# A two-layer attention and MoE kernel: head loaded in pieces, MoE weights split in place, roots by one power instruction a tile, queries normalised inside the exponential

## The chip, the cores and the metric

One Trainium2 chip, all 8 cores, one program on each. The four sequences of 256 tokens are divided so that each core computes 128 output rows of one sequence, and reads the other 128 rows of the same sequence for its attention keys. Nothing is exchanged between cores. The metric is the device time in microseconds of the slowest core; lower is better.

## The reference

The input x is (4, 256, 256) in fp32. Each of four blocks adds its result for the layer-normalised x to x:

- L0 attention: RMS norm, `h @ w_qkv` into queries, keys and values of 16 heads of 16; an RMS norm of each head's query and key over its 16 elements with scales `q_scale` and `k_scale`; rotation by position; a window of 64 keys; softmax; the attended values through `w_o`. The same probabilities, times a decay and a gate, weigh the keys, and their sum goes through a memory MLP (1024 wide) whose sigmoid scales the attention. Then RMS norm and a gated FFN (682 wide).
- L0 FFN: a shared MLP, and one expert matrix times the sum of a softmax over the two largest routing logits.
- L1 attention: latent attention with 16 heads of 128. The products of its weight matrices (`W_UQ` with `W_UK`, `W_UV` with `W_O`) are formed inside the kernel, head by head ("fuse").
- L1 MoE: 16 experts of 176 hidden columns, six chosen per token by softmax weights, and a shared expert that is handled as two more. The kernel computes all 18 units for every token and multiplies by weights that are zero where an expert isn't chosen.

## The kernel before

The kernel is written engine by engine: one function each for TensorE (`tensor`), ScalarE (`scalar`), VectorE (`vector`), GpSimd/POOL (`gpsimd`) and the sync queue SP (`sync`). Each issues its instructions in the order written, and waits on named semaphores (`at("name", ...)`) that the producer raises (`mark`). There is no scheduler: the order is the program text.

**Tiles.** Tokens are two tiles of 128 partitions, t = 0 (the core's own) and t = 1. Everything up to the latents of L1 runs for both tiles; from there for tile 0 alone.

**Transfers.** SP issues every DMA. First the two tiles of x, the early small operands (identity, norm weights), `w_qkv` (832 KB), the rest of the small operands (mask included), `w_wo`, then four fuse pieces of 1158 KB, the memory and FFN weights, small ones and `w_moe0`. `moe1` waits until bacc is done and the fuse weights are free, `moe2` until the FFN weights are free, since they take their places in SBUF.

**Head** (lines 359 to 394, 798 to 811, 1058 to 1153). TensorE runs nine matmuls of ones to warm up, turns the normalised tiles (`turn`), and projects each into a 512-column and a 320-column PSUM bank (line 370). ScalarE squares the 512 columns of queries and keys (L807) and copies them to SBUF (L808). VectorE sums the squares of each head (`squares`), then forms the rotation (`sines`, `cosines`, `rotated`). The reciprocal root of the 32 sums per token is found by a bit trick and three Newton steps: on POOL for tile 0, on VectorE, woven between other work, for tile 1. `normed` multiplies queries and keys by it into Q2. TensorE turns Q2 (`turn_heads`, L382), between the first products of the L1 fusion (`fuse_qk` L341, `fuse_vo` L354), and `score_pair` (L408, L415) computes the scores, with the mask laid down first by an identity matmul in bf16.

**Attention.** The queries carry a negative sign, so that VectorE's minimum (`least`, L1169) over the scores is the bias of ScalarE's exponential with scale -1 (`exps`, L854). TensorE turns the probabilities and weighs values and keys (`turn_probs`, `weigh`); POOL prepares a rearranged copy VKX.

**POOL** computes, besides these, `bacc` (a sum over 16 heads of a bias times the output weights, lines 1456 and 1459), and the one-column reciprocal root of each norm by a power instruction (`rsqrt`, L1411), for which the engines ahead wait.

**MoE** (lines 729 to 784). Units 0 and 1 (`WHOLE`) multiply in fp32 (L736). For units 2 to 17 the weights are split into two fp32r halves, high and low, 128x704 each (`split`, lines 285 and 287), into seven pairs of buffers, and TensorE adds three products (L743). POOL makes seven splits ahead of the last norm's root, six more behind it, and VectorE three, between its MoE products. `moe_turn` and `moe_sum` (L754, L763) turn the hidden columns and sum them through the second matrices.

## Time and profile before

| | |
|---|---|
| median of 3 runs | 158.04 us (157.09 to 158.41) |
| profiled execution, its own time | 157.79 us |
| its span on the slowest core (core 6) | 156.0 us |
| spans of the eight cores | 154.1 to 156.0 us |
| TensorE busy (matmul) | 143.9 us, 92% of the span |
| VectorE, ScalarE, POOL busy | 81.6, 68.4, 70.8 us |
| the chain that ended last | 76% TensorE, 9% VectorE, 5% ScalarE, 5% DMA |
| DMA | 22.3 MB, mean 143 GB/s |

The time of an execution is longer than its span by what lies around it, 1.8 us here. Busy time says how long instructions of an engine were under way; a matmul counts until its modelled end. "L763" is line 763 of the kernel.

### The profile page before, as it was taken

To read this page: it belongs to the slowest core of one execution; us is meant where nothing else is said; L and a number is where in the kernel's file an instruction comes from. 1 tells how busy PE (TensorE), PEld (TensorE's weight loads), DVE (VectorE), ACT (ScalarE), POOL (GpSimd) and SP (SyncE) were. 2 spreads that over 40 slices of the span, in tenths; PEclk is the share of its full clock that TensorE was granted. 3 is DMA by queue.
4 is the path that set the end of the run, shared out by engine and by line. 5 is a ranking of instruction groups with operands and counts; after the bars stand their busy time and mean duration, and the time that the engine had idled before them with its cause. 6 is when DMAs were issued, how large, how long until landed. Compare 5 with 4: busy or idle time off the path is not lost.

```text
span 156.0 us, 3075 instructions; the slowest of 8 cores (154.1 to 156.0 us)
## 1 busy us (share of the span) xinstructions
PE 143.9 (92%) x1165; PEld 120.1 (77%) x1165; DVE 81.6 (52%) x241; ACT 68.4 (44%) x211; POOL 70.8 (45%) x98
## 2 busy tenths in 40 slices
PE   7469996999999999999999898899988999999992
PEld 7335665667889998999988895677757799999971
DVE  1634899636734162625166549555715679842211
ACT  3214663699872131311125554677650642233330
POOL 1801899699950040301011309999501069997000
PEclk9956999999999999999999999999999999999999
DMA  5999999999957960000029992800000000000000
GB/s 79 231 296 290 337 323 355 333 311 340 328 209 258 286 275 0 0 4 0 0 71 316 271 362 95 303 4 2 0 0 0 4 0 0 0 4 0 0 0 34
DMA packets 4622, 22.31 MB, mean 143 GB/s; under 512 B 640, under 2 KB 1152, under 8 KB 2944
## 3 DMA queue, kind: packets, MB, share of 16 engines
q1 hardware_dynamic: 4608, 22.13, 44.3%
q8 instruction: 9, 0.15, 0.3%
q14 instruction: 5, 0.04, 0.1%
HBM read 21.99 MB, written 0.13 MB: 142 GB/s over the span
## 4 chain that ended last, share of the span: by engine, by line
PE 76%; DVE 9%; ACT 5%; DMA 5%; issue 2%; SPq 1%; POOL 0%; ACTq 0%
PE ps L743 10%; PE ps L528 7%; PE ps L763 7%; PE ps L370 5%; PE ps L465 5%; DMA w_qkv<-in_w 5%; PE ps L473 4%; PE ps L537 3%; PE ps L685 3%; PE ps L691 3%; PE ps L415 3%; PE ps L664 3%; PE ps L650 3%; PE ps L628 2%; PE ps L424 2%
## 5 line engine op out<-in xcount | busy, mean ns | idle before, releaser
L1411 POOL TENSOR_TENSOR rs<-ve,negh 128x1 f32<-128x1 f32 x11 | 6.6, 607 | 48.6 <-DVE ve L1041 27.0
L1005 ACT ACTIVATE SG<-ps 128x176 f32<-128x176 f32 x18 | 5.7, 317 | 16.1 <-PE ps L743 16.0
L763 PE MATMUL ps<-fuse_place,QT 128*128 128x256 f32 (+1 forms) x50 | 12.2, 381 | 0.1
L1459 POOL TENSOR_TENSOR bacc<-bacc,btmp 128x256 f32<-128x256 f32 x15 | 11.3, 753 | 1.3
L1398 DVE SCALAR_TENSOR_TENSOR rope_place<-SG,cw,ps 128x176 f32<-128x176 f32 x16 | 6.1, 393 | 10.8 <-ACT SG L1005 10.8
L528 PEld LDWEIGHTS ps<-HT,mlp_place 128*128 128x128 f32 x96 | 11.0, 192 | 0.1
L528 PE MATMUL ps<-HT,mlp_place 128*128 128x128 f32 x96 | 11.0, 275 | 0.0
L370 PE MATMUL ps<-w_qkv,HT 128*128 128x512 f32 (+1 forms) x16 | 8.5, 706 | 2.3 <-DMA w_qkv<-in_w 2.3
L972 ACT ACTIVATE P<-ps,l1m 128x256 f32<-128x256 f32 x16 | 7.4, 469 | 6.7 <-DVE l1m L1330 6.6
L763 PEld LDWEIGHTS ps<-fuse_place,QT 128*128 128x128 f32 (+1 forms) x50 | 9.0, 190 | 1.4 <-ACT QT L1020 0.5
L854 ACT ACTIVATE P<-ps,mx 128x128 f32<-128x128 f32 x32 | 9.5, 437 | 1.0 <-DVE mx L1169 1.0
L370 PEld LDWEIGHTS ps<-w_qkv,HT 128*128 128x128 f32 x16 | 4.2, 268 | 6.4 <-issue 3.6
L1456 POOL TENSOR_SCALAR btmp<-fuse_place 128x256 f32<-128x256 f32 x15 | 8.1, 538 | 0.2
L1169 DVE TENSOR_REDUCE mx<-ps 128x4 f32<-128x512 f32 x8 | 5.2, 686 | 5.2 <-PE ps L415 5.2
L465 PE MATMUL ps<-MEMT,mlp_place 128*128 128x128 f32 x64 | 7.7, 277 | 0.1
L465 PEld LDWEIGHTS ps<-MEMT,mlp_place 128*128 128x128 f32 x64 | 7.5, 192 | 0.3 <-ACT MEMT L873 0.2
L341 PEld LDWEIGHTS ps<-fuse_place 128*128 128x128 f32 (+1 forms) x64 | 6.0, 165 | 0.5 <-issue 0.4
L341 PE MATMUL ps<-fuse_place 128*128 128x65 f32 (+1 forms) x64 | 6.2, 245 | 0.0
L664 PE MATMUL ps<-SM,P 128*128 128x128 f32 x32 | 4.9, 277 | 1.0 <-ACT P L972 1.0
L1326 DVE TENSOR_REDUCE l1m<-ps 128x2 f32<-128x512 f32 x8 | 5.4, 678 | 0.7 <-PE ps L650 0.7
L691 PE MATMUL ps<-NTW,UT 128*128 128x256 f32 x16 | 5.1, 398 | 0.7 <-DVE UT L1342 0.7
L861 ACT COPY PTd<-ps 128x512 f32<-128x512 f32 x8 | 5.2, 650 | 1.2 <-PE ps L424 1.2
(264 smaller groups left out, 390.3 us busy)
## 6 DMA issues: line engine op xcount, KB each, us to landing
fuse_place<-in_w SPq DMA_DIRECT2D x4, 1158.0 KB, 16.0
mlp_place<-in_w SPq DMA_DIRECT2D x4, 1056.0 KB, 13.3
mlp_place<-in_w SPq DMA_DIRECT2D x3, 768.0 KB, 27.8
mlp_place<-in_w SPq DMA_DIRECT2D x4, 512.0 KB, 22.8
fuse_place<-in_w SPq DMA_DIRECT2D x2, 1024.0 KB, 11.5
fuse_place<-in_w SPq DMA_DIRECT2D x1, 1152.0 KB, 5.5
w_moe<-in_w SPq DMA_DIRECT2D x1, 1056.0 KB, 18.3
fuse_place<-in_w SPq DMA_DIRECT2D x1, 1056.0 KB, 6.6
```

The source lines that it names most:

```text
L341: p = x.matmul(bank[fuse_bank[j]][0:QROWS[k], k * 130 + i * 65:k * 130 + i * 65 + 65], uq[:, k * 128:k * 128 + QROWS[k]], uk, start=True, ...
L370: p = x.matmul(bank[b][:, 0:n], HT[:, k, t * 128:t * 128 + 128], W["qkv"][:, k * 832 + o:k * 832 + o + n], start=k == 0, stop=k == 1)
L465: p = x.matmul(bank[2 + s][:, i * 128:i * 128 + 128], mem_w(j, k), MEMT[:, k, t * 128:t * 128 + 128], start=k == 0, stop=k == 1)
L528: p = x.matmul(bank[b + which][:, i * 128:i * 128 + 128], ffn_w(j, which, k), HT[:, k, t * 128:t * 128 + 128], start=k == 0, stop=k == 1)
L664: p = x.transpose(bank[4 + j % 2][:, s * 128:s * 128 + 128], PB[j % 3][:, i, kc * 128:kc * 128 + 128], ident)
L691: x.matmul(bank[2][:, 0:256], UT[j % 2][:, :], NTW[:, j, :], start=False, stop=j == 7, skip_group_check=True).then_inc(*mark("l1o", j))
L743: p = x.matmul(b, HTP[i][:, k, :], part(u)[j][:, k * 2 * EXP_HID:(k + 1) * 2 * EXP_HID], start=k == 0 and n == 0, stop=k == 1 and n == 2)
L763: p = x.matmul(bank[2][:, 0:256], HMT[g % 2][0:n, i * 128:i * 128 + 128], moe_down(c)[0:n, :], start=c == 0, stop=c == MOE_CHUNKS - 1, ski ...
L854: p = x.activation(P[u % 3][:, i, :], bank[u % 4][:, i * KEYS:(i + 1) * KEYS], ACT.Exp, bias=mx[:, u, i:i + 1], scale=-1.0)
L972: p = x.activation(PB[j % 3][:, i, :], bank[l1_score_bank[j % 3]][:, i * 256:i * 256 + 256], ACT.Exp, bias=l1m[:, j, 4 + i:5 + i], scale=- ...
L1456: x.tensor_scalar(to[:, :], wo, bv, 1.0, ALU.mult, ALU.mult).then_inc(*mark("bt"))
L1459: x.tensor_tensor(bacc[:, :], bacc[:, :], to[:, :], ALU.add).then_inc(*mark("bt"))
```

## The change

- Head: the small operands come in three transfers, the early ones before tile 1 of x, the rotation tables and scales after the first piece of `w_qkv`, the mask and later biases after the third fuse piece. `w_qkv` comes in two pieces, queries and keys (512 columns of each half) and then values and gate. `w_wo` moves behind the fuse pieces. Eleven warm-ups run first and six more after the first turning; tile 1 is turned after the first projection.
- The copy of the projections is gone; the rotation reads PSUM. The roots of the 32 sums are one power instruction of 128x32 a tile, on POOL. Queries aren't normalised: `rotated` writes them to Q2 directly, and the reciprocal root enters as the scale column of the exponential, and as a factor of its bias, which is now minus the maximum (`most` takes the place of `least`, with one more small instruction). Keys are normalised as before. The gate's factor `gq` is computed by ScalarE; the normalised inputs XN are computed between the attention's maxima.
- MoE: all 18 units are split, all by POOL. The low half is written over the raw weights; the high halves have 14 places. Units 0 to 2 are split after bacc, 3 to 5 between the roots of the second norm, 6 to 13 after the latents and before the last norm's root, 14 to 17 after the routing weights. TensorE takes the three products of a unit in the order high-high, high-low (both halves of the input dimension), then low-high.

```diff
-WHOLE = 2
-SPLIT_BEFORE = 7
-VECTOR_SPLITS = (9, 12, 15)
-WARM_UP = 9
+HIGH_SLOTS = 14
+WARM_UP = (11, 6)
...
-PIECES = [("qkv", 2 * (3 * D + GATE_HID)), ("wo", 2 * D)]
+PIECES = [("qkv", 2 * (3 * D + GATE_HID))]
 PIECES += [(f"fuse{i}", 4 * FUSE_N) for i in range(4)]
+PIECES += [("wo", 2 * D)]
...
-    fuse_place = sb("fuse_place", [128, HEADS * FUSE_N])
-    mlp_place = sb("mlp_place", [128, 8 * 512 + 6 * 768])
+    raw = ExitStack()
+    fuse_place = sb("fuse_place", [128, HEADS * FUSE_N], of=raw)
+    mlp_place = sb("mlp_place", [128, 8 * 512 + 6 * 768], of=raw)
+    moe0_place = sb("moe0_place", [128, MOE_N], of=raw)
+    raw.close()
+    fuse_low = sb("fuse_low", [128, HEADS * FUSE_N], R32)
+    mlp_low = sb("mlp_low", [128, 8 * 512 + 6 * 768], R32)
+    moe0_low = sb("moe0_low", [128, MOE_N], R32)
...
+    HIGH = [sb(f"high{i}", [128, 4 * EXP_HID], R32) for i in range(6)]
     QH = sb("QH", [128, L1H // 2, 2, TILE], R32)
-    SPLITS = 7
-    PARTS = [[sb(f"part{i}{n}", [128, 4 * EXP_HID], R32) for n in ("hi", "lo")] for i in range(SPLITS)]
+    HIGH += [sb(f"high{i}", [128, 4 * EXP_HID], R32) for i in range(6, HIGH_SLOTS)]
...
-        return PARTS[(u - WHOLE) % SPLITS]
...
+        return HIGH[u % HIGH_SLOTS][:, :], unit_low(u)
+    def unit_low(u):
+        low, o = (moe0_low, 0) if u < 3 else (fuse_low, 0) if u < 6 else (mlp_low, (u // 3 - 2) * MOE_N)
+        return low[:, o + u % 3 * 4 * EXP_HID:o + (u % 3 + 1) * 4 * EXP_HID]
...
-        for _ in range(WARM_UP):
-            x.matmul(bank[7][:, 0:128], ones[:, :], ones[:, :], start=True, stop=True)
+        def keep_warm(n):
+            for _ in range(n):
+                x.matmul(bank[0][:, 0:128], ones[:, :], ones[:, :], start=True, stop=True)
+        keep_warm(WARM_UP[0])
         e.wait_ge(*at("sm"))
-        for t in range(NT):
-            turn(0, t)
-        e.wait_ge(*at("w_qkv"))
-        for t in range(NT):
+        turn(0, 0)
+        keep_warm(WARM_UP[1])
...
+        def project(t, o, n, b):
             turned(0, t)
-            for o, n, b in ((0, 512, 2 * t), (512, 320, 2 * t + 1)):
-                for k in range(2):
-                    p = x.matmul(bank[b][:, 0:n], HT[:, k, t * 128:t * 128 + 128], W["qkv"][:, k * 832 + o:k * 832 + o + n],
-                                 start=k == 0, stop=k == 1)
-                p.then_inc(*mark("proj", t, b % 2))
+            for k in range(2):
+                p = x.matmul(bank[b][:, 0:n], HT[:, k, t * 128:t * 128 + 128], W["qkv"][:, k * 832 + o:k * 832 + o + n],
+                             start=k == 0, stop=k == 1)
+            p.then_inc(*mark("proj", t, b % 2))
+        e.wait_ge(*at("w_qk"))
+        project(0, 0, QK_N, 0)
+        turn(0, 1)
+        e.wait_ge(*at("w_vg"))
+        project(0, QK_N, D + GATE_HID, 1)
+        project(1, 0, QK_N, 2)
+        project(1, QK_N, D + GATE_HID, 3)
         def turn_heads(t):
...
-            if u < WHOLE:
+            e.wait_ge(*at("split", u))
+            for n, (i, j) in enumerate(((0, 0), (0, 1), (1, 0))):
+                if i:
+                    e.wait_ge(*at("htlo"))
+                else:
+                    e.wait_ge(*at("hthi"))
                 for k in range(2):
-                    p = x.matmul(b, HT[:, k, 0:128], moe_w(u, k), start=k == 0, stop=k == 1)
-            else:
-                e.wait_ge(*at("htlo"))
-                e.wait_ge(*at("split", u))
-                for k in range(2):
-                    for n, (i, j) in enumerate(((0, 0), (0, 1), (1, 0))):
-                        p = x.matmul(b, HTP[i][:, k, :], part(u)[j][:, k * 2 * EXP_HID:(k + 1) * 2 * EXP_HID],
-                                     start=k == 0 and n == 0, stop=k == 1 and n == 2)
+                    p = x.matmul(b, HTP[i][:, k, :], part(u)[j][:, k * 2 * EXP_HID:(k + 1) * 2 * EXP_HID],
+                                 start=k == 0 and n == 0, stop=k == 1 and n == 2)
...
-        e.wait_ge(*at("sm2"))
-        x.activation(MB[:, :, :].rearrange("p t k -> p (t k)"), small("mask"), ACT.Copy, scale=-1.0).then_inc(*mark("maskb"))
-        for t in range(NT):
-            pa, pv = bank[2 * t], bank[2 * t + 1]
...
+        def squared(t):
             e.wait_ge(*at("proj", t, 0))
-            x.activation(SQ[t][:, :], pa[:, :], ACT.Square).then_inc(*mark("sq", t))
-            x.copy(QKf[t][:, :], pa[:, :]).then_inc(*mark("qkf", t))
+            x.activation(SQ[t][:, :], bank[2 * t][:, :], ACT.Square).then_inc(*mark("sq", t))
...
+        squared(0)
+        turn_copy(0, 1, small("nw")[:, 0:1])
+        values(0)
+        squared(1)
+        values(1)
...
+        e.wait_ge(*at("sm3"))
+        x.copy(MB[:, :, :].rearrange("p t k -> p (t k)"), small("mask")).then_inc(*mark("maskb"))
         heads_turned(1)
         fuse(5)
+        dk = small("dk")
+        e.wait_ge(*at("gt"))
         for t in range(NT):
-            e.wait_ge(*at("gq"))
-            e.wait_ge(*at("q2", t))
+            x.activation(gq[:, t:t + 1], gt[:, t:t + 1], ACT.Identity, bias=dk[:, t:t + 1], scale=dk[:, t:t + 1]).then_inc(
+                *mark("gq", t))
+        for t in range(NT):
+            e.wait_ge(*at("gq", t))
+            e.wait_ge(*at("k2", t))
             x.activation(VK[t][:, :, 16:32], Q2[t][:, 16:32, 0:16], ACT.Copy, scale=gq[:, t:t + 1]).then_inc(*mark("vk", t))
...
-            e.wait_ge(*at("least", u))
...
-                p = x.activation(P[u % 3][:, i, :], bank[u % 4][:, i * KEYS:(i + 1) * KEYS], ACT.Exp, bias=mx[:, u, i:i + 1], scale=-1.0)
+                h = 4 * i + score_unit(u)[1]
+                p = x.activation(P[u % 3][:, i, :], bank[u % 4][:, i * KEYS:(i + 1) * KEYS], ACT.Exp, bias=mb[:, u, i:i + 1],
+                                 scale=rq[:, score_unit(u)[0], h:h + 1])
...
-        for t in range(NT):
+            if t:
+                e.wait_ge(*at("sm"))
+                turn_copy(0, 0, small("nw")[:, 1:2])
             normalize(0, t)
-        for t in range(NT):
-            turn_copy(0, t, small("nw")[:, 1:2])
...
-        for t in range(NT):
+        e.wait_ge(*now("tab"))
+        turn_copy(0, 1, small("nw")[:, 1:2])
+        def inputs_normed(t):
             e.wait_ge(*at("rs", 5, t))
             x.tensor_scalar(XN[:, t, :], X[:, t, :], mv[:, 0, t, 0:1], rs[:, 5, t:t + 1], ALU.subtract, ALU.mult).then_inc(*mark("xn", t))
-        e.wait_ge(*now("tab"))
...
-            e.wait_ge(*at("ss", t))
-            x.tensor_scalar(hs[:, t, :], ss[:, t, :], -0.5, None, ALU.mult)
-            x.tensor_scalar(rq[:, t, :].bitcast(I32), ss[:, t, :].bitcast(I32), -0.5, RSQRT_BITS, ALU.mult, ALU.add).then_inc(
-                *mark("rq0", t))
...
-            e.wait_ge(*at("qkf", t))
-            q4 = QKf[t][:, :].rearrange("p (s h d) -> p s h d", s=2, d=16)
+            q4 = bank[2 * t].rearrange("p (s h d) -> p s h d", s=2, d=16)
...
         def rotated(t):
             e.wait_ge(*at("sin", t))
             e.wait_ge(*at("cos", t))
-            x.tensor_tensor(QC_[t][:, :], QC_[t][:, :], SQ[t][:, :], ALU.add).then_inc(*mark("rot", t))
+            e.wait_ge(*at("q2z"))
+            x.tensor_tensor(Q2[t][:, 0:16, 0:16], QC_[t][:, 0:256].rearrange("p (h d) -> p h d", d=16),
+                            SQ[t][:, 0:256].rearrange("p (h d) -> p h d", d=16), ALU.add).then_inc(*mark("q2", t))
+            x.tensor_tensor(QC_[t][:, 256:512], QC_[t][:, 256:512], SQ[t][:, 256:512], ALU.add).then_inc(*mark("rot", t))
         def gate(t):
...
-            e.wait_ge(*at("q2z"))
-            x.tensor_tensor(Q2[t][:, :, 0:16], QC_[t][:, :].rearrange("p (h d) -> p h d", d=16),
-                            rq[:, t, :].unsqueeze(2).to_broadcast([128, 32, 16]), ALU.mult).then_inc(*mark("q2", t))
+            x.tensor_tensor(Q2[t][:, 16:32, 0:16], QC_[t][:, 256:512].rearrange("p (h d) -> p h d", d=16),
+                            rq[:, t, 16:32].unsqueeze(2).to_broadcast([128, 16, 16]), ALU.mult).then_inc(*mark("k2", t))
...
+        normed(0)
         squares(1)
-        between = iter((lambda: sines(1), lambda: cosines(1), lambda: gate(0), lambda: normed(0), lambda: rotated(1), lambda: gate(1)))
-        e.wait_ge(*at("rq0", 1))
-        for i in range(3):
-            x.tensor_tensor(nt[:, 1, :], rq[:, 1, :], rq[:, 1, :], ALU.mult).then_inc(*mark("dv"))
-            step = now("dv")
-            next(between)()
-            e.wait_ge(*step)
-            x.tensor_tensor(nt[:, 1, :], nt[:, 1, :], hs[:, 1, :], ALU.mult).then_inc(*mark("dv"))
-            step = now("dv")
-            next(between)()
-            e.wait_ge(*step)
-            x.scalar_tensor_tensor(out=rq[:, 1, :], in0=nt[:, 1, :], scalar=1.5, in1=rq[:, 1, :], op0=ALU.add, op1=ALU.mult).then_inc(
-                *mark("rqV", 1))
-            S.value["rq", 1] = at("rqV", 1)
-            e.wait_ge(*at("rq", 1))
+        sines(1)
+        gate(0)
+        cosines(1)
+        rotated(1)
         normed(1)
+        gate(1)
...
-        e.wait_ge(*at("gt"))
-        x.scalar_tensor_tensor(out=gq[:, :], in0=gt[:, :], scalar=1.0, in1=small("dk"), op0=ALU.add, op1=ALU.mult).then_inc(*mark("gq"))
-        def least(u):
+        def most(u):
             e.wait_ge(*at("score", u // 2))
-            x.tensor_reduce(mx[:, u, :], bank[u % 4].rearrange("p (i n) -> p i n", i=4), AX_X, ALU.min).then_inc(*mark("least", u))
+            t, r = score_unit(u)
+            x.tensor_reduce(mx[:, u, :], bank[u % 4].rearrange("p (i n) -> p i n", i=4), AX_X, ALU.max).then_inc(*mark("dv"))
+            e.wait_ge(*now("dv"))
+            x.scalar_tensor_tensor(out=mb[:, u, :], in0=mx[:, u, :], scalar=-1.0,
+                                   in1=rq[:, t, 0:16].rearrange("p (f g) -> p f g", g=4)[:, :, r], op0=ALU.mult,
+                                   op1=ALU.mult).then_inc(*mark("most", u))
...
-            least(u)
+            most(u)
         weighed(0)
         weighed(1)
-        least(6)
+        most(6)
         weighed(2)
-        least(7)
+        inputs_normed(0)
+        most(7)
         weighed(3)
+        inputs_normed(1)
         weighed(4)
...
         x.tensor_tensor(X1[:, 0, :], X[:, 0, :], bank[2][:, 0:256], ALU.add).then_inc(*mark("st"))
...
     def gpsimd(x):
         e = Waits(x)
+        def split(u):
+            e.wait_ge(*at(f"w_moe{u // 3}"))
+            if u >= HIGH_SLOTS:
+                e.wait_ge(*at("moeg", u - HIGH_SLOTS))
+            high, low = part(u)
+            x.tensor_scalar(high, unit_w(u), 1.0, 0.0, ALU.mult, ALU.add).then_inc(*mark("high"))
+            e.wait_ge(*now("high"))
+            x.tensor_tensor(low, unit_w(u), high.bitcast(F32), ALU.subtract).then_inc(*mark("split", u))
...
-        for t in range(1):
-            e.wait_ge(*at("rq0", t))
-            for i in range(3):
-                x.tensor_tensor(nt[:, t, :], rq[:, t, :], rq[:, t, :], ALU.mult).then_inc(*mark("nt"))
-                e.wait_ge(*now("nt"))
-                x.tensor_tensor(nt[:, t, :], nt[:, t, :], hs[:, t, :], ALU.mult).then_inc(*mark("nt"))
-                e.wait_ge(*now("nt"))
-                x.tensor_scalar(nt[:, t, :], nt[:, t, :], 1.5, None, ALU.add).then_inc(*mark("nt"))
...
+        for t in range(NT):
+            e.wait_ge(*at("ss", t))
+            x.tensor_tensor(rq[:, t, :], ss[:, t, :], negh[:, :].to_broadcast([128, 32]), ALU.pow).then_inc(*mark("rq", t))
...
+        e.wait_ge(*at("tqk", 1, 0))
+        e.wait_ge(*at("vk", 1))
+        for u in range(3):
+            split(u)
         for t in range(NT):
             rsqrt(1, t)
             e.wait_ge(*at("x1", t))
             x.tensor_tensor(X[:, t, :], X[:, t, :], X1[:, t, :], ALU.add).then_inc(*mark("xs", t))
+            e.wait_ge(*at("weigh", 7))
+            for u in ((3, 4), (5,))[t]:
+                split(u)
...
+        e.wait_ge(*at("sm3"))
...
-        units = [u for u in range(WHOLE, UNITS) if u not in VECTOR_SPLITS]
-        for u in units[:SPLIT_BEFORE]:
-            split(e, x, "splitP", u)
+        for u in range(6, HIGH_SLOTS):
+            split(u)
         rsqrt(4, 0)
-        for u in units[SPLIT_BEFORE:]:
-            split(e, x, "splitP", u)
+        e.wait_ge(*at("cw"))
+        for u in range(HIGH_SLOTS, UNITS):
+            split(u)
...
-        for t in range(NT):
-            x_.dma_start(X[:, t, :], xv[:, t, :]).then_inc(*mark(f"xin{t}", by=16))
+        x_.dma_start(X[:, 0, :], xv[:, 0, :]).then_inc(*mark("xin0", by=16))
         x_.dma_start(SM[:, 0:SM_EARLY], sm[:, 0:SM_EARLY]).then_inc(*mark("sm", by=16))
-        x_.dma_start(W["qkv"], w[128 * W_OFF["qkv"]:128 * (W_OFF["qkv"] + SIZE["qkv"])].rearrange("(p n) -> p n", p=128)).then_inc(
-            *mark("w_qkv", by=16))
-        x_.dma_start(SM[:, SM_EARLY:SM_N], sm[:, SM_EARLY:SM_N]).then_inc(*mark("sm2", by=16))
+        x_.dma_start(X[:, 1, :], xv[:, 1, :]).then_inc(*mark("xin1", by=16))
+        qkv = w[128 * W_OFF["qkv"]:128 * (W_OFF["qkv"] + SIZE["qkv"])].rearrange("(p k n) -> p k n", p=128, k=2)
+        qkv_to = W["qkv"].rearrange("p (k n) -> p k n", k=2)
+        x_.dma_start(qkv_to[:, :, 0:QK_N], qkv[:, :, 0:QK_N]).then_inc(*mark("w_qk", by=16))
+        x_.dma_start(SM[:, SM_EARLY:SM_LATE], sm[:, SM_EARLY:SM_LATE]).then_inc(*mark("sm2", by=16))
+        x_.dma_start(qkv_to[:, :, QK_N:], qkv[:, :, QK_N:]).then_inc(*mark("w_vg", by=16))
...
+            if name == "fuse2":
+                x_.dma_start(SM[:, SM_LATE:SM_N], sm[:, SM_LATE:SM_N]).then_inc(*mark("sm3", by=16))
```

## Rows read from the trace of the kernel before

**Rows 1.** The list of cores: span, mean granted TensorE clock.
```profile
core 6: 156.0 us, clock 0.978
core 7: 154.2 us, clock 1.000
```

**Rows 2.** Line 408, cores 6, then 7: ns minimum/median/maximum, first and last start in us.
```profile
L408 PE MATMUL ps<-MB,identb x8: 376/379/389, 28.2 to 37.3; 128*128 128x512 bf16 x8
...
L408 PE MATMUL ps<-MB,identb x8: 376/379/389, 26.5 to 35.6; 128*128 128x512 bf16 x8
```

**Rows 3.** Windows: us; busy PE, PEld, DVE, ACT, POOL; clock; DMA share; GB/s.
```profile
1.00:4.86 3.86, 3.85 (x18) 3.66 (x18) 1.32 (x6) 1.29 (x2) 0.56 (x1) 1.00 0.82 123
4.86:9.16 4.30, 0.85 (x6) 0.41 (x5) 1.67 (x7) 0.75 (x3) 2.82 (x8) 0.84 0.93 250
9.16:16.65 7.49, 7.49 (x13) 3.79 (x14) 4.08 (x16) 1.98 (x5) 1.44 (x4) 0.64 0.97 307
16.65:28.16 11.51, 9.74 (x84) 7.34 (x83) 10.97 (x31) 7.17 (x32) 10.34 (x20) 1.00 0.98 337
28.16:43.41 15.25, 15.13 (x272) 11.12 (x272) 8.70 (x26) 13.56 (x48) 13.18 (x23) 1.00 1.02 330
43.41:58.41 15.00, 14.99 (x130) 13.92 (x131) 5.86 (x19) 5.69 (x10) 3.33 (x5) 1.00 0.74 254
```

**Rows 4.** The chain that ended last: start us, length us, what.
```profile
2.09 7.03 DMA w_qkv<-in_w
...
28.16 0.59 PE ps L408 x2
...
58.41 0.22 PE ps L321 x2
...
121.37 2.46 PE ps L736 x8
...
127.18 1.94 PE ps L743 x12
```

**Rows 5.** Timeline of TensorE and its weight loads: start us, us, what.
```profile
1.01 3.85 PE L361 MATMUL ps<-ones 128*128 128x128 f32 x18 [1.01 <-POOL ones L1414]
...
10.17 0.34 PEld L370 LDWEIGHTS ps<-w_qkv,HT 128*128 128x128 f32 x1 [0.52 <-issue]
11.03 0.34 PEld L370 LDWEIGHTS ps<-w_qkv,HT 128*128 128x128 f32 x1 [0.52 <-issue]
```

**Rows 6.** Groups of VectorE, 13 to 29 us: count, busy us, mean ns, idle before.
```profile
L1129 DVE TENSOR_TENSOR Q<-rope_place,rq 128x512 f32<-128x512 f32 x2 | 2.4, 1176 | 0.1
L1103 DVE TENSOR_TENSOR rope_place<-rope_place,ST 128x256 f32<-128x256 f32 x4 | 1.6, 452 | 0.0
...
L1089 DVE TENSOR_REDUCE ss<-rope_place 128x32 f32<-128x512 f32 x2 | 1.4, 686 | 2.6 <-ACT rope_place L807 2.6
...
L1158 DVE COPY KT<-ps 128x512 f32<-128x512 f32 x2 | 1.4, 675 | 0.0
```

**Rows 7.** Groups of POOL over the whole span, the same columns.
```profile
L1459 POOL TENSOR_TENSOR bacc<-bacc,btmp 128x256 f32<-128x256 f32 x15 | 11.3, 753 | 1.3
...
L1411 POOL TENSOR_TENSOR rs<-ve,negh 128x1 f32<-128x1 f32 x11 | 6.6, 607 | 48.6 <-DVE ve L1041 27.0 <-DVE ve L1219 17.8 <-DVE ve L1063 3.7
...
L287 POOL TENSOR_TENSOR part3lo<-fuse_place,part3hi 128x704 fp32r<-128x704 f32 x1 | 1.7, 1677 | 0.1
...
L1431 POOL TENSOR_TENSOR nt<-nt,hs 128x32 f32<-128x32 f32 x3 | 0.9, 292 | 0.2
```

**Rows 8.** Windows of one microsecond, columns as in rows 3.
```profile
4.00:5.00 1.00, 0.86 (x6) 0.67 (x5) 0.71 (x4) 0.30 (x1) 0.56 (x1) 1.00 1.02 158
45.00:46.00 1.00, 1.00 (x22) 0.84 (x20) 0.00 (x0) 0.65 (x2) 0.10 (x1) 1.00 0.30 127
```

**Rows 9.** Timeline of POOL: start us, us, what, idle before it and releaser.
```profile
44.37 0.73 POOL L1459 TENSOR_TENSOR bacc<-bacc,btmp 128x256 f32<-128x256 f32 x1
56.51 1.03 POOL L1411 TENSOR_TENSOR rs<-ve,negh 128x1 f32<-128x1 f32 x1 [11.41 <-DVE ve L1219]
```

48 lines of the change are left out of this document (17 added, 31 removed).

## The prediction, made before the change was run

> **What bounds the kernel now.** The list of cores comes first: the slowest core's span is 156.0 us, the fastest's 154.2 [rows 1]. The instruction that opens the first attention's scores (line 408) starts at 28.2 on the one and 26.5 on the other [rows 2]. The spans differ by 1.8, and what follows that instruction takes 127.8 and 127.7 us. A microsecond gained ahead of the scores is thus one gained at the end, unless something behind takes it back.
>
> Behind it TensorE has hardly any holes: it is busy for 15.1 of 15.25 us in the stretch from 28.16 and for 15.0 of 15.0 from 43.41, and in the MoE stage the groups of the chain follow each other without a wait, as at 127.18 [rows 3, 4]. Ahead of it the matmul clock is granted at 0.64 of full from 9.16 to 16.65, and TensorE has 1.8 us of holes from 16.65 to 28.16 [rows 3]. The chain of waits says what those are: weights w_qkv until 9.11, then projections, ScalarE's squares, a VectorE chain that ends with the normalising multiply of tile 1, then the turned heads and the scores at 28.16 [rows 4]. The head is what the change must shorten; the rest is mainly moved work.
>
> **The projections.** They run half their time at the lower clock (1.2 GHz), after a stretch in which TensorE was busy for only 0.85 of 4.3 us [rows 3, 5]. The weight loads of the 512-column records stand 0.86 us apart there [rows 5], so at the full clock a record takes 0.43. Now 17 warm-ups surround the first turning instead of 9 before it. At the 3.85 us that 9 take from 1.01 [rows 5], 11 last until 5.7; six more, 1.4 to 2.6 us, fill the time to about 8. I take the full clock for the projections.
>
> The first piece of weights ends 320 KB earlier in the queue than w_qkv did. At 307 GB/s [rows 3] that is 1.05 us, less 0.2 for shorter rows: 8.2 instead of 9.1 (bounds 7.0 and 9.1). Four records of 0.43 put queries and keys of tile 0 at 9.9, ScalarE's square (0.60) at 10.5, and the first sums of squares (0.69 and 0.2, waits included) at 11.5. The second half of the projections, at full clock, ends by 14.5 and is not what is waited for.
>
> **VectorE's chain** [rows 6]. Removed are the copy of the projections by ScalarE (0.58 each, beside other work), nine Newton instructions of tile 1 (0.9 + 1.1 + 0.6 us, in part between others), the half and the bit trick (0.4 a tile), and the 512-wide multiply of 1.18 a tile becomes 256 wide, 0.6. The sum written in two halves costs 0.75 for 0.69, two instructions for one. Reading PSUM instead of SBUF costs nothing that I can see beyond 0.05 each. Let P be the duration of the 32-column power instruction on POOL. The keys of tile 1 are normalised at 11.5 + P + 0.6 (keys of tile 0) + 0.95 (sums of tile 1) + the longer of 3.0 (sines 0.9, gate 0.65, cosines 0.7, sum 0.75) and P, + 0.6, so at 16.65 + P up to P = 3.0 and at 13.65 + 2P beyond.
>
> **P itself** isn't in the trace. The same instruction one column wide takes 607 ns. A product takes 292 ns at 32 columns and 753 at 256 [rows 7], so 2.06 ns a column and 226 ns fixed; the power has 0.38 us more. If all of that is fixed, P = 0.607 + 31 x 0.002 = 0.67 us. If all is paid per column, P = 0.23 + 32 x 0.38 = 12.4 us. The nearest row is the power itself, where the first column holds a fixed part and a filled-up pipeline in unknown shares; for the product the first column costs 110 times a later one. I take P between 2 and 4 us, 0.05 to 0.11 us a column. It is the choice that decides the case.
>
> **The transfers as a floor.** Through the third fuse piece 5255 KB were ordered before. By the rates of the stretches (475 KB to 4.86, then 250, 307 and 337 GB/s) [rows 3] they had moved by 20.8; w_qkv, 1154 KB in order, landed when 1550 had moved, 1.3 us behind, so fuse2 landed near 21.9. In the first microseconds rows of 528 to 1024 bytes move at 158 GB/s with the engines full [rows 8], against 307 for the 6.6 KB rows of w_qkv. Over 16 engines that is 85 ns for a row of 0.84 KB and 347 for one of 6.6 KB: 47 ns a row and 0.045 ns a byte. By this the new pieces ahead of fuse0 (256 rows of 2 KB, 128 of 0.66, 256 of 1.28) take 4.5 us where w_qkv, the small operands and w_wo took 5.35. So fuse2 lands at 21.05 and the mask, 1.2 us behind, at 22.25. The skill, "DMA: Bandwidth & Descriptors", section Specifications, puts the smallest transfer at line rate at 512 bytes; by it only the 543 KB fewer would count, 1.6 us, and the scores would start at 23.3. The rows here contradict that, and I go by them.
>
> TensorE then has fuse_qk(4) from 21.05 (0.8), the heads of tile 1 turned (1.09) at 22.95, and VectorE copies the keys (0.68 [rows 6] and 0.41) until 24.05. ScalarE's mask copy (0.42) and its copy of the turned queries (0.58) end at 23.3; the wait for the mask stands ahead of the latter and of fuse(5), and only those two are queued behind it. Scores start at **24.1**, 4.05 us earlier, as long as the keys are ready by 21.85, so for P up to 4.1. Beyond, the start is 15.9 + 2P.
>
> **Behind the scores.** Each maximum gets a small product behind it, 0.2 us and a wait. Only the first stands on the path, since VectorE is busy 8.7 of 15.25 us there [rows 3]: +0.25. Moving the normalised inputs there (0.8 us) hides the same way; without that cover they would cost 0.8. The scale by a column in the exponentials I price at nothing: they already take a bias column. The gate's factor moved to ScalarE is two small instructions of 0.2 us in the queue ahead of vk, which is needed 5 us later.
>
> **The splits.** All move to POOL, at 0.78 + 1.68 us each [rows 7]. VectorE loses three (near 9 us), in the stage where TensorE never waits [rows 4]: no gain. Units 0 to 2 now come after bacc, which ends at 45.1 [rows 9], and after w_moe0. Transfers run dry at 45.4 [rows 8]; 512 more rows at 47 ns over 16 engines make it up to 46.9. Three splits take 7.5 us: POOL is free at 52.9 to 54.4. Behind them waits the root for the second norm, whose input comes at 56.42 - 3.8 = 52.6. Root 0.55 (the 1.03 at 56.51 [rows 9] is the longest of eleven), product on ScalarE 0.51 and the gaps: 54.05 to 55.55. TensorE asks for it at 58.41 - 3.8 = 54.6 [rows 4, 9]. Loss between nothing and 0.95; I take 0.4. Units 3 and 4 (5 us) stand ahead of the next root, with the input 8 us behind the first: covered. Unit 5 has the 7 us before the third root. Units 6 to 13 take 20.1 us from the latents near 90 and end by 110.5, against a root asked for near 115. The last four start after the routing near 120 and take 10 to 13 us; TensorE gets to them 20 us after it starts on the experts. The wait for the routing holds nothing else on POOL.
>
> In the MoE stage two units as whole fp32 take 2.46 us, two as three products 1.94 [rows 4]: -0.5. The low half of the input is ready while the first four products run.
>
> **Sum.** -4.05 + 0.25 + 0.4 - 0.5 = -3.9 us, from the profiled execution's 157.79 us to 153.9. That execution lies 0.25 below the median of 158.04, so I say **154.0**.
>
> **Rivals.** (a) *The power instruction is paid per column.* VectorE's normalising of tile 0 waits for it, and tile 1's squares are queued behind that, so it counts twice: from P = 4.1 the gain shrinks, at P = 6.1 the scores start where they do now, and beyond it the kernel is slower. P = 9 gives 33.9, so +5.75 + 0.25 - 0.5 = 163.3 us; P = 12.4 gives 170. For it: 0.38 us for one column leaves room for anything, and nothing in the trace excludes it. Against: no other POOL row grows like that, and POOL's later work (bacc 24 us after the roots) would still just be in time, so there is no second loss. 0.16 for P over 6.1; 0.12 for 4.1 to 6.1, about 155.5.
>
> (b) *The splits take the gain back.* Beside busy VectorE, splits last 3.3 us (1.06 and 2.21 at 135.1). Three of them from 46.9 free POOL at 56.8, and the norm's turning starts at 57.95 instead of 54.6: the head's gain is gone but for 0.45, and the time is 156.85. For: POOL goes straight from bacc to the splits. Against: VectorE is 39% busy in that stretch [rows 3]. 0.09.
>
> (c) *The head doesn't get warm, or the piece comes no sooner.* With records of 0.86 us from 8.2, the squares of tile 1 come at 18.1 and with P = 4 the scores at 25.9, so 157.79 - 2.25 + 0.25 - 0.5 = 155.3 us. 0.08.
>
> (d) The forecast: 0.55.
>
> The skill, "GPSIMD Engine Reference", section 3.1, gives a two-input elementwise loop 2.6 cycles an element at 1.2 GHz; an estimate from that page for 32 columns is 0.07 us over the fixed part, which is P's lower end, and then the scores start at 24.1 too. The product's 2.06 ns a column agrees with it; for the power no run here shows it.
>
> **Range and chances.** The range goes from the floor at line rate with no loss to the splits (0.8 and 0.4 below the forecast, and 0.4 for an earlier first piece), 152.4, through (b), (c) and the mild half of (a) to 158.8; what is left out is most of (a) beyond 6.1 and a little below. This kernel's measurement can tell about 1%, 1.6 us, from no change. Faster by more: 0.53 of (d), 0.06 of (c), 0.09 of (a)'s mild half, 0.02 of (b), so 0.70. Within: 0.14. Slower: 0.16.
>
> **What would show it.** The width price: POOL's power row at 128x32 and VectorE's wait ahead of the keys' product. The floor: line 408's successor at 24 to 25, and whether the wait before it is for the keys, the mask or fuse2. The clock: 1.00 in the projections. The splits: TensorE's wait at the turning of the second norm, now zero, 0.4 to 1 if I am right. The MoE stage 0.5 us shorter. A POOL row over 6 us makes the prediction wrong; so would an unchanged start of the scores.

## The result and the profile after

The changed kernel takes 164.3 us (162.0 to 164.6) where the kernel before takes 158.04: 1.037 times as long, 95% interval 1.032 to 1.042. The forecast was 154.0, in a range up to 158.8. It was wrong in sign, by 10 us. Some executions of every kernel here run with a granted clock near 0.83 on two or more cores and then take 173 to 180 us, the kernel before included (175 to 177); such times are set beside no others.

The list of cores (span, mean granted TensorE clock), cores 3 and 6, to be set beside [rows 1]:

```profile
core 3: 162.3 us, clock 0.947
...
core 6: 156.3 us, clock 1.000
```

Before, the slowest core had 156.0 and a core at clock 1.000 had 154.2. So there are two losses: about 2.1 us on a core whose clock stays up, and up to 6.0 more on the six whose clock doesn't. The page of core 3 shows where the second lies (busy tenths of TensorE, then its clock in tenths, in 40 slices of 4.06 us), and TensorE's waits between 18 and 62 us give what stands ahead of it:

```profile
PE   7999849999959999999999899799998899999993
...
PEclk9999995558996999999999999999999999999999
```

```profile
PE ps L390 <- DVE Q L1148: 2.0, 1, 2.0
PE ps L459 <- DVE AM L1193: 1.6, 1, 1.6
```

TensorE waits 2.0 us for the normalised keys of tile 1 and runs at half clock, the 1.2 GHz level, right behind. The six cores that lose the clock wait 1.9 to 2.5 us there, the two that keep it 1.2 and 1.6. On core 3 the second wait, for VectorE's products AM until 47.0, is followed by another fall, 0.58 from 48 to 52 us. The stretches of cores 6 and 3 behind that wait (columns as in rows 3):

```profile
24.60:28.00 3.40, 2.35 (x43) 1.55 (x42) 1.61 (x5) 2.93 (x14) 3.23 (x6) 1.00 1.01 370
28.00:44.00 16.00, 13.42 (x234) 9.87 (x234) 11.70 (x34) 15.13 (x42) 14.63 (x25) 1.00 1.00 327
...
24.60:28.00 3.40, 3.37 (x18) 2.37 (x22) 2.18 (x7) 2.50 (x14) 3.15 (x6) 0.50 1.00 341
28.00:44.00 16.00, 16.00 (x226) 11.23 (x226) 8.76 (x22) 12.59 (x34) 14.72 (x26) 0.70 1.01 333
```

What TensorE waited for is in the chain that ended last, core 6, answering to [rows 4]:

```profile
2.09 5.05 DMA w_qkv<-in_w
7.18 1.98 PE ps L370 x4
9.85 0.69 DVE ss L1111
10.82 5.44 POOL rq L1451
16.78 0.61 DVE ss L1111
17.67 5.43 POOL rq L1451
23.20 0.64 DVE Q L1148
...
26.23 0.59 PE ps L416 x2
...
59.22 0.22 PE ps L319 x2
...
122.20 5.02 PE ps L749 x30
```

The power instruction takes 5.4 us, twice on the path, as one follows the other. Scores start at 26.2, against 28.2 on the same core before [rows 2]: the head gains 1.9 us, not 4.05. From there to the turning of the second norm it took 30.25 us before (28.16 to 58.41 [rows 4]) and takes 32.99 now. ScalarE bounds that stretch (15.13 of 16.00 busy), and its exponentials have become longer (ns minimum/median/maximum; the same instruction before had 361/442/518):

```profile
L873 ACT ACTIVATE P<-ps,mb,rq x32: 450/560/692, 28.9 to 43.1; 128x128 f32<-128x128 f32 x32
```

From the second norm to the MoE it is 63.0 us, as before, and from there to the end 34.1 for 34.6. Core 6 thus ends 0.3 us later than it did, and it had run its projections at clock 0.64 before. Core 7 had kept its clock before and started its scores at 26.5: against it the head has gained 0.3 us and the whole is 2.1 longer. The cores that lose the clock come later still.

### The profile page after: what moved, and what is told of

It reads as the page before. It is cut to its first block, busy times and chain, and to the rows that moved or that the text cites. A ratio compares the mean times of both kernels' runs of the same rounds, so it can differ in the third digit from the quotient of the medians.

```text
span 162.3 us, 3109 instructions; the slowest of 8 cores (156.3 to 162.3 us)
## 1 busy us (share of the span) xinstructions
PE 151.1 (93%) x1185; PEld 127.4 (79%) x1185; DVE 73.8 (46%) x231; ACT 71.1 (44%) x211; POOL 86.5 (53%) x98
## 4 chain that ended last, share of the span: by engine, by line
PE 79%; DVE 8%; POOL 7%; ACT 3%; issue 2%; ACTq 0%; DVEq 0%; POOLq 0%
PE ps L749 11%; POOL rq L1451 7%; PE ps L536 7%; PE ps L769 7%; PE ps L473 5%; PE ps L481 4%; PE ps L360 4%; PE ps L423 4%; PE ps L545 3%; PE ps L693 3%; PE ps L699 3%; PE ps L432 3%; PE ps L672 3%; PE ps L658 2%; PE ps L636 2%; PE ps L445 2%
## 5 line engine op out<-in xcount | busy, mean ns | idle before, releaser
L1430 POOL TENSOR_TENSOR mlp_low<-mlp_place,high 128x704 fp32r<-128x704 f32 x12 | 20.3, 1688 | 1.0
L1428 POOL TENSOR_SCALAR high<-mlp_place 128x704 fp32r<-128x704 f32 x12 | 9.4, 781 | 9.7 <-PE ps L615 5.3
L873 ACT ACTIVATE P<-ps,mb,rq 128x128 f32<-128x128 f32 x32 | 12.1, 478 | 2.3 <-DVE mb L1179 2.3
L1451 POOL TENSOR_TENSOR rq<-ss,negh 128x32 f32<-128x32 f32 x2 | 10.8, 5425 | 4.2 <-DVE ss L1113 4.2
L749 PE MATMUL ps<-high,HThi 128*128 128x352 f32 x36 | 10.0, 358 | 0.0
L473 PE MATMUL ps<-MEMT,mlp_place 128*128 128x128 f32 x64 | 8.9, 301 | 0.0
L749 PE MATMUL ps<-high,HTlo 128*128 128x352 f32 x36 | 8.8, 323 | 0.0
L473 PEld LDWEIGHTS ps<-MEMT,mlp_place 128*128 128x128 f32 x64 | 8.6, 216 | 0.1
L360 PE MATMUL ps<-ones 128*128 128x128 f32 x34 | 6.9, 388 | 1.0 <-POOL ones L1437 1.0
L360 PEld LDWEIGHTS ps<-ones 128*128 128x128 f32 x34 | 6.6, 300 | 1.0 <-POOL ones L1437 1.0
## 6 DMA issues: line engine op xcount, KB each, us to landing
mlp_place<-in_w SPq DMA_DIRECT2D x4, 1056.0 KB, 12.4
```

The source lines that it names most:

```text
L360: x.matmul(bank[0][:, 0:128], ones[:, :], ones[:, :], start=True, stop=True)
L473: p = x.matmul(bank[2 + s][:, i * 128:i * 128 + 128], mem_w(j, k), MEMT[:, k, t * 128:t * 128 + 128], start=k == 0, stop=k == 1)
L749: p = x.matmul(b, HTP[i][:, k, :], part(u)[j][:, k * 2 * EXP_HID:(k + 1) * 2 * EXP_HID], start=k == 0 and n == 0, stop=k == 1 and n == 2)
L873: p = x.activation(P[u % 3][:, i, :], bank[u % 4][:, i * KEYS:(i + 1) * KEYS], ACT.Exp, bias=mb[:, u, i:i + 1], scale=rq[:, score_unit(u)[ ...
L1428: x.tensor_scalar(high, unit_w(u), 1.0, 0.0, ALU.mult, ALU.add).then_inc(*mark("high"))
L1430: x.tensor_tensor(low, unit_w(u), high.bitcast(F32), ALU.subtract).then_inc(*mark("split", u))
```

## The experiments

The theory after the traces: the power's price per column and the exponentials' scale column eat the head's gain, and the wait ahead of the keys lets the clock fall. Rivals: only one of the two matters; the clock falls for a reason of its own; the pieces or the splits lose.

**What the power costs by width.** The kernel before, with powers of several widths behind bacc and, at the end of POOL's work, of 16 sums, 16 ones and 64 ones:

```diff
+        for i, n in enumerate((2, 4, 8, 16)):
+            x.tensor_tensor(wide[:, i, 0:n], ss[:, 0, 0:n], negh[:, :].to_broadcast([128, n]), ALU.pow)
...
+        for i, (src, n) in enumerate(((ss, 16), (ones, 16), (ones, 64))):
+            v = ss[:, 1, 0:n] if src is ss else ones[:, 0:n]
+            x.tensor_tensor(wide[:, 4 + i, 0:n], v, negh[:, :].to_broadcast([128, n]), ALU.pow)
```

> The kernel before, with seven more power instructions on POOL whose results nobody reads: 2, 4, 8 and 16 columns in its idle stretch behind bacc, and at its end 16 columns of real sums, 16 and 64 columns of ones. Theory (the power is paid per column): the line through 0.56 us at one column and 5.43 at 32 has 0.157 us a column, so 0.72, 1.03, 1.66, 2.9 us for 2 to 16 and 10.5 for 64, the same for sums and ones. Rival (a step, or a price that depends on the values): 16 columns of ones differ from 16 of sums, or 2 to 8 columns stay near 0.6.

Groups of POOL (count, busy us, mean ns, idle before):

```profile
L1484 POOL TENSOR_TENSOR wide<-ones,negh 128x64 f32<-128x64 f32 x1 | 10.5, 10519 | 0.1
L1484 POOL TENSOR_TENSOR wide<-ss,negh 128x16 f32<-128x16 f32 x1 | 2.9, 2917 | 0.0
L1484 POOL TENSOR_TENSOR wide<-ones,negh 128x16 f32<-128x16 f32 x1 | 2.9, 2906 | 0.1
...
L1463 POOL TENSOR_TENSOR wide<-ss,negh 128x2 f32<-128x2 f32 x1 | 0.7, 730 | 0.0
```

From 16 to 64 columns it is 7.61 us, 0.159 a column, and 16 ones cost what 16 sums do: the price goes by the column, and these two sets of values don't change it. The theory holds. By the same rows a power has some 0.4 us of fixed time (an estimate: 2.91 less 16 x 0.159), so that the 0.6 us of one column [rows 7] are mostly fixed. The kernel's single run, 162.1 us, is not compared, as the extra powers lie in it.

**The scale column alone**, in the kernel before:

```diff
-                p = x.activation(..., ACT.Exp, bias=mx[:, u, i:i + 1], scale=-1.0)
+                p = x.activation(..., ACT.Exp, bias=mx[:, u, i:i + 1], scale=neg1[:, i:i + 1])
```

> The kernel before with one thing of the change: the exponentials take their scale from a column of a tile that holds -1.0, where a constant stood. Theory (the scale column costs ScalarE 0.11 us for each of 32 exponentials, in a stage where ScalarE has no holes): the group of exponentials goes from 437 to about 550 ns in the mean and the kernel is 2.5 to 3.2 us slower, about 161. Rival (the stage lost its time to VectorE's product behind each maximum and to the moved normalised inputs): nothing of these is here, so 158.0 within 0.5.

160.1 us (158.8 to 160.2), ratio 1.013 (1.005 to 1.021): +2.0 us, where 2.5 to 3.2 was expected: the theory holds in kind, at a smaller price. Its row, and that of the same instruction in the kernel before:

```profile
L856 ACT ACTIVATE P<-ps,mx,neg x32: 452/592/727, 30.9 to 44.9; 128x128 f32<-128x128 f32 x32
```

```profile
L854 ACT ACTIVATE P<-ps,mx x32: 361/442/518, 30.6 to 42.7; 128x128 f32<-128x128 f32 x32
```

The shortest instance costs 91 ns more, the median 150. The Trainium skill, "ScalarE: Activation LUTs", section "What ACT_TABLE_LOAD costs", says that each operand given as a 128x1 column adds about 93 ns. The shortest rows agree, the medians lie above. An estimate from that page for 32 exponentials is 3.0 us.

**The power alone**, in the kernel before, for both tiles. The Newton steps on VectorE go too, and its order in the head is that of the change:

```diff
-        for t in range(1):
...
+        for t in range(NT):
+            e.wait_ge(*at("ss", t))
+            x.tensor_tensor(rq[:, t, :], ss[:, t, :], negh[:, :].to_broadcast([128, 32]), ALU.pow)
```

> The kernel before with one thing of the change alone: the power on GpSimd for both tiles (and the order of VectorE that goes with it) in place of the Newton steps. The rest (queries normalised on VectorE, one qkv transfer, separate splits) is as before. Theory (5.43 us each, one behind the other, is too long at this place): first sum of squares at 13.9, roots done at 19.4 and 24.8, the queries' and keys' product of tile 1 at 24.9 instead of 23.4, scores 1.4 to 1.8 us later than before, TensorE idle for over 2 us ahead of them, and the granted clock lower behind that on some cores; time 160 to 162. Rival (two units of Newton work gone from VectorE pay for it): within 0.5 us of the kernel before.

165.5 us, ratio 1.049 (1.044 to 1.053), so +7.6. The theory's direction holds, its size (160 to 162 us) was too small: the scores start at 29.7 to 31.6, where before they start at 26.4 to 28.2. The rest goes with the clock: five cores with a mean of 0.948 to 0.958 end at 162.6 to 163.6, the other three at 157.8 to 159.5. The timeline of its slowest core:

```profile
14.65 5.53 POOL L1415 TENSOR_TENSOR rq<-ss,negh 128x32 f32<-128x32 f32 x1 [6.21 <-DVE ss L1091]
...
21.86 5.53 POOL L1415 TENSOR_TENSOR rq<-ss,negh 128x32 f32<-128x32 f32 x1 [1.68 <-DVE ss L1091]
...
28.46 1.97 PE L382 MATMUL ps<-SM,Q 128*128 128x128 f32 x8 [4.02 <-DVE Q L1125]
```

The second power starts 1.7 us after the first ends, as VectorE stands in the keys' product of tile 0, waiting, with tile 1's squares queued behind it; the expectation had left that out. TensorE waits 4.0 us, and its eight matmuls then take 1.97 us where it is 1.09 at full clock.

**Each undone, and both.** newton2 has the Newton steps of before in place of the power; qn2 has queries normalised by VectorE and a constant scale; newton_qn2 has both. Their code is that of the kernel before at these places.

> The kernel after with the Newton steps of before in place of the power on GpSimd; exponentials keep their scale column. Theory: scores start at 24 to 25.5 us, the 2 us wait for tile 1's keys is gone, and with it the fall of the granted clock behind it; the exponentials keep their 0.11 to 0.15 us each over before; time about 157 (156 to 158.5), so 6 to 7 us under the kernel after, and level with the kernel before. Rival (the power is hidden, the loss is the exponentials alone): about 163, as the kernel after.

159.1 and 159.5 us, scores from 24.2 to 25.0. The wait for the keys is gone and with it some 5 us. The theory holds for the cause, but the time stays 0.6 us and more above the expected range. Part of that is seen behind the attention: on six cores a one-column instruction of VectorE ahead of POOL's root takes 0.84 or 1.70 us where it takes 0.22 on the other two, and TensorE waits up to 1.3 us. The next kernels say why.

> The kernel after with queries normalised on VectorE again (one 128x512 product for queries and keys, exponentials with scale minus 1, reduction to the least, no product behind it). The power on GpSimd is kept. Theory: four exponentials in 1.15 to 1.3 us rather than 1.6 to 1.7, worth about 2 to 3 us of the attention stage; the wider product (about 0.6 us more) and the query transposes, now behind the power, cost 1 to 1.5 us; time 161 to 163. Rival (the power costs nothing that counts, the scale column is all): 158 or less.

162.8 us, ratio 1.030 (1.024 to 1.036). The power alone keeps most of the loss: the wait ahead of the turning is now 3.5 us on the slowest core, since queries stand behind the power too, and the scores start at 27.7 to 29.4.

```profile
PE ps L390 <- DVE gsl L1134: 3.5, 1, 3.5
```

> The kernel after with both named parts undone: reciprocal roots by the three Newton steps of the kernel before, queries normalised on VectorE with constant scale in the exponentials. Kept are the cut qkv transfer, the order of the head and the splits in place. Theory (the two named parts carry the loss, the head in pieces and the splits gain): first score matmul at 24 to 25.5 us on a core, four exponentials in about 1.15 to 1.28 us, no wait of 2 us for the keys, time about 154.5 (153.5 to 156), under the kernel before. Rival (the pieces or the splits themselves lose, through the queues or SBUF traffic): no faster than the kernel before, 158 or more, with scores starting after 26 us or the stretch from the last weighed value to the MoE longer than the 63.8 us of the kernel before.

159.8 us (159.5 to 161.6), ratio 1.016 (1.009 to 1.023). The theory falls: with both named parts undone the kernel still loses, though the scores start at 24.4 to 25.6. The rival is right that something takes the gain back. The timeline of VectorE and POOL, core 1, says what:

```profile
52.31 1.70 DVE L1238 SCALAR_TENSOR_TENSOR ve<-mv 128x1 f32<-128x1 f32 x1
52.32 1.68 POOL L1438 TENSOR_TENSOR moe_low<-moe_place,high 128x704 fp32r<-128x704 f32 x1
...
54.04 0.15 DVE L1241 TENSOR_SCALAR ve<-ve 128x1 f32<-128x1 f32 x1
...
54.82 1.98 POOL L1438 TENSOR_TENSOR moe_low<-moe_place,high 128x704 fp32r<-128x704 f32 x1
...
56.76 0.56 POOL L1442 TENSOR_TENSOR rs<-ve,negh 128x1 f32<-128x1 f32 x1
```

The variance behind the attention is there at 54.2, but POOL is in the third split and reaches the root at 56.8, 2.6 us late. And VectorE's one-column instruction takes 1.70 us and ends with POOL's subtraction beside it; on two others it takes as long, on five 0.84, and 0.22 where no split runs. TensorE waits 2.3 to 3.3 us for the norm behind this root, and on six of eight cores the clock falls behind that wait (means of 0.978 to 0.989). So without the scale column the kernel is no faster than newton2: the root, at 56.3 to 57.2, has become the bound. In the kernel after this could not be seen, since it came to that place later, when the three splits were done (core 6: last split until 55.4, variance at 57.2).

**The splits moved.** newton_qn2 with nothing ahead of the root:

```diff
-        for u in range(3):
-            split(u)
         for t in range(NT):
             rsqrt(1, t)
...
-            for u in ((3, 4), (5,))[t]:
+            for u in ((0, 1), (2, 3))[t]:
                 split(u)
         for L in (2, 3):
             for t in range(NT):
                 rsqrt(L, t)
+                if (L, t) == (2, 0):
+                    split(4)
+                    split(5)
```

> The kernel with Newton steps and normalised queries (newton_qn2) with GpSimd's six early splits moved: none ahead of the reciprocal root of the sum behind the attention; two behind the first, two behind the second, two behind the third. Theory (in newton_qn2 the head's gain reached DVE's ve at 54.0 us and was then lost on GpSimd, whose three splits held the root until 56.7, 2.7 us; the idle TensorE behind it also brought its granted clock down on six of eight cores): the root starts within 0.3 us of ve at about 54 to 55, the clock stays at 1.00 on most cores behind it, spans about 152.7 to 154.5, time 155 (154 to 156.5), under the kernel before. Rival (the splits' place is innocent, the memory kernels' weights or another wait ends that stretch): the root starts at 54 to 55, but spans and time stay as in newton_qn2, 159.8.

> The same kernel as nq_late again, for its time against the kernel before: one undisturbed run gave 155.41, its cores 151.4 to 153.6 us. Theory: 155.3 (154.8 to 156), 1.5% under the kernel before. Rival (that run was a lucky one): within 0.5% of the kernel before.

Both are the same kernel. The one run of nq_late that can be compared took 155.4 us. nq_late2 has 154.4 us (154.3 to 156.5), ratio 0.984 (0.977 to 0.990) to the kernel before and, by the two ratios, 0.95 to the kernel after. It beats both, and the theory holds: the rival, that the splits' place is innocent, falls. In two of its six runs, 156.4 and 156.5, one core still has a clock of 0.977 or 0.988. On the same core 1 and from the page:

```profile
52.45 0.22 DVE L1238 SCALAR_TENSOR_TENSOR ve<-mv 128x1 f32<-128x1 f32 x1
52.71 0.15 DVE L1241 TENSOR_SCALAR ve<-ve 128x1 f32<-128x1 f32 x1
...
53.01 0.97 POOL L1442 TENSOR_TENSOR rs<-ve,negh 128x1 f32<-128x1 f32 x1 [11.34 <-DVE ve L1241]
```

```profile
PEclk9999999999999999999999999999999999999999
```

In this execution all eight cores end between 151.6 and 152.6 us, with no clock under 0.997. What the scale column would cost in this kernel, with the splits out of the way, was not run.

**The hole filled.** The kernel after, with seven matmuls that nothing needs in TensorE's wait for the keys:

```diff
             for s in (0, 1):
+                if t and s:
+                    for _ in range(7):
+                        x.matmul(bank[1][:, 0:128], ones[:, :], ones[:, :], start=True, stop=True)
                 e.wait_ge(*at(("q2", "k2")[s], t))
```

> The kernel after with seven filler 128x128 matmuls in TensorE's wait for the keys of tile 1. The same work otherwise; the matmuls end before the keys are there. Theory (the granted clock falls because TensorE stands idle there): clock 1.00 on most cores from 24 to 40 us, time 2 to 4 us under the kernel after, 158 to 161. Rival (the clock falls for another reason, or it does not matter since VectorE and ScalarE bound the stage): same slices at 0.5 in TensorE's clock, or full clock and the same time as the kernel after.

161.4 us (159.7 to 162.7). The ratio to before, from its two fastest runs, is 1.014 (1.008 to 1.021) where the kernel after has 1.037, so it is some 3 us under that kernel, as the theory says. Five of eight profiled cores have 0.999 or more, against two; the best run has it on all, with spans of 157.0 to 157.8. Cores 1 and 2 still fell: TensorE waited 1.0 for the keys and 1.05 more for their copies, where the five waited up to 0.6 and the same 1.0. So filling the hole brings the clock back on most cores, and the clock is worth that much; what decides for one core isn't settled by these runs.

**The power in halves, keys first**, all else as after:

```diff
+        for half, name in ((1, "rk"), (0, "rq")):
+            for t in range(NT):
+                e.wait_ge(*at("ss", t))
+                o = half * 16
+                x.tensor_tensor(rq[:, t, o:o + 16], ss[:, t, o:o + 16], negh[:, :].to_broadcast([128, 16]), ALU.pow).then_inc(
+                    *mark(name, t))
```

> The kernel after with the power cut in halves: the 16 key columns of both tiles first, the 16 query columns behind them (they are wanted only by the product behind the maximum). Theory (0.155 us a column; only the 32 columns ahead of the keys make the wait): 2.9 us for each half, keys' roots at 14.4 and 17.4 us, no wait for tile 1's keys, scores from 24.5 to 25.5 us, clock 1.00 on most cores, time as with the Newton steps and the scale column, 159 to 160 (loss left over: the exponentials). Rival (the start of the power or its competition with VectorE, not its columns, makes it long): halves of 4 us or more, the wait stays, 162 or more.

> The same kernel as keysfirst again, the power in halves of 16 columns with the keys' halves ahead, everything else as in the kernel after. Its halves took 2.90 us each and the scores started at 25.1 to 25.8 us. Theory: with the wait for the keys gone the granted clock stays at 1.00 on most cores from 24 to 40 us, and the time is that of the kernel with Newton steps and the scale column, 159 to 160.5. Rival (the queries' halves, up to 24 us, now delay the first products behind the maximum, or POOL's later work): first exponentials 1 us later behind their maximum than with the Newton steps, 162 or more.

Both are the same kernel, and only keysfirst2 has times that can be compared: 160.1, 161.1 and 163.1 us, ratio 1.019 (1.013 to 1.026). In keysfirst2:

```profile
L1453 POOL TENSOR_TENSOR rq<-ss,negh 128x16 f32<-128x16 f32 x4 | 11.5, 2900 | 4.6 <-DVE ss L1113 4.6
...
PE ps L445 <- ACT PTd L881: 1.5, 1, 1.5
```

The halves are 2.90 us as said and the scores start at 23.8 to 25.7; the wait for the keys is gone. The rival's sign isn't there: the first exponential starts 0.9 to 1.4 us behind its maximum, in newton2 1.1 to 1.2. From 24 to 40 us the clock stays on six cores, as expected. But on five it falls somewhere all the same: on core 4 ahead of the scores, on cores 0 and 3 behind 40 us, on core 7 from 33, and on core 6 from about 33 to 51 us, where TensorE waits 1.5 us for ScalarE's copy at 33.3. With the long exponentials TensorE has waits of 1.0 to 1.6 us in the attention on every core; in nq_late2 none from 20 to 62 us is over 0.7. So the power's wait was one cause of lost clock and not the only one.

The kernels after_hole and after_newton are those of hole2 and newton2, and the verdicts given there stand for these expectations too:

> The changed kernel with seven more warm-up matmuls in TensorE's wait for the keys of tile 1; the wait itself stays. Theory (the clock falls because of that hole, and costs the cores where it falls 4 to 5 us): the granted clock is 1.00 from 24 to 38 us on all or nearly all cores, all spans come to those of the two undisturbed cores, 156.3 to 157.5, and the time is 158 to 159.5 instead of 164.3. Rival (the clock falls for another reason, as the low demand of the small score matmuls): the low stretch and 164 stay.

> The changed kernel with the roots found as before: bit trick and three Newton steps, POOL for tile 0, VectorE for tile 1; queries still normalised in the exponential, everything else as changed. Theory (5.4 us of power instruction twice on the path, and the clock behind it): scores start between 24.0 and 25.5, the clock stays, and with the scale column still paid the time is 157.8 - 3.2 + 2.9 - 0.35, near 157 (156 to 158.5). Rival (the transfers in pieces are what holds the scores up): the scores still start near 26 to 27, and the time is 159 or more.

## Why the prediction was wrong, point by point

**What failed first: P.** The choice of 2 to 4 us between bounds of 0.67 and 12.4 was made without a row of a wide power, and P measured 5.43. The bound from per-column cost, 0.23 + 32 x 0.38, is more than twice that. P lay between 4.1 and 6.1, to which the prediction gave 0.12. The formula for that case holds: 15.9 + 2P = 26.8, and cores begin at 26.2 to 27.5. On core 6 that cost 2.1 us of the head's gain. The prediction had a product at 2.06 ns a column and, in the Trainium skill, "GPSIMD Engine Reference", section 3.1, 2.6 cycles an element for an elementwise loop with two inputs, as the low end; the power's column costs 0.159 us, some 77 times the product's. The one-column row hides that price in its 0.6 us.

**What failed second: the exponentials at nothing.** The step said that they already take a bias column. A second column adds 0.09 to 0.15 us to each of 32, in the one stretch where ScalarE has 13.56 of 15.25 us busy [rows 3]. With the product behind the maximum (forecast +0.25) the stage lost 2.7 us.

**What was missing: the clock behind a hole.** The prediction watched the clock in the projections and priced a wait of TensorE at its own length. On six of eight cores slower matmuls followed the wait. The six cores end 2.6 to 6.0 us behind core 6. No term of the sum and no rival had this; rival (a) even argues that there is no second loss.

**The sum, put right.** On core 6, whose clock stayed up: head -1.93 (28.16 to 26.23), attention +2.74, splits 0, MoE and end -0.5, together +0.3; 156.0 + 0.3 = 156.3, which is its span. The forecast had -4.05, +0.25, +0.4 and -0.5. The rest, from 156.3 to the slowest core's 162.3, is there by the turning of the second norm (59.05 on core 6, 64.97 on core 3): 0.7 us of it is a later start of the scores, the other 5.2 lie where core 3's clock is down.

**What held.** The first piece of weights lands at 7.1 on core 6, which is 1.1 before the forecast and inside its bounds; the projections run at clock 1.00, and tile 0's sums are there at 10.7 to 12.1 (forecast 11.5). With P out of the way the scores start at 24.3 to 25.2 in nq_late2 (24.1). The MoE stage gains its 0.5. The slowest core ends at 152.6 there, 3.4 less than before, for a forecast of 3.9.

**The splits.** Taken at a loss of 0.4, they cost nothing in the kernel after, for a reason that the prediction didn't have: everything came late. When the head did gain, rival (b) happened, in newton_qn2: POOL comes to the root at 56.3 to 57.2, forecast 56.8. Its ground was another one, though. A split lasts 2.5 to 2.8 us and not 3.3; w_moe0 lands at 48.4 to 49.3, some 2 us later than the 46.9 that was worked out, and VectorE is held up as well. That the root comes so near to 56.8 is thus partly luck. Its chance was 0.09.

**The rivals.** (a) came true in kind: P fell into its mild half, for which it names 155.5 us. By its formula P = 5.43 gives 156.1, and the kernel took 8 us more, since the exponentials and the clock came on top. Its other half, a P over 6.1, did not come. (c) didn't happen.

## What to carry to other kernels

A price that is read from a one-column row says little of a wide one; where the per-column part decides, time the width or cut the instruction so that what the path needs comes first. Count the column operands of an instruction repeated 32 times on the bounding engine. And price a new hole of TensorE at more than its length: look at the granted clock behind each hole of a microsecond or more, core by core. In the kernel after, waits of 1.2 and 1.6 us left it up on two cores and waits of 1.9 to 2.5 us were followed by a fall on six, but one core of newton_qn2 kept its clock behind a wait of 2.6 us, so the length alone doesn't tell.

An order on an engine that hides well in a slow kernel (three splits ahead of a root) turns into the bound once the kernel ahead of it is faster. So changes bundled in one step are worth testing one by one, and once a stage has gained, the place to look is the wait behind it.
